# One subtraction and one scaling swap engines, and all five engines get a new order: hypergraph convolutions and masked attention on 64 graphs

## What was changed

- The low part of x1's transpose, `x1T_lo`, is computed by GpSimd, for all pairs but the last two, which stay on VectorE.
- The scaling of `hT` by the degrees' parts, `hb`, leaves GpSimd, where it was one 128x512 instruction a pair, for ScalarE, where it is four activations of 128x128.
- The order of the iterations changes on TensorE, ScalarE, VectorE and GpSimd, and so does the order ahead of the loop and behind it. On TensorE the last products of an iteration (node matrix, z, attention, sx) now stand at the head of the next, between and around `values`.

```diff
@@ -560,26 +560,26 @@
                           stop=True).then_inc(last_att_done, 1)
 
             def iteration(p):
+                z_transposed(p.back(5))
+                node_matrix(p.back(1))
                 values(p.back(5))
+                sx(p.back(1), 0)
+                attention(p.back(6))
+                sx(p.back(1), 1)
                 scores(p.back(5))
                 sh(p.back(2), 1)
                 sh(p.back(2), 0)
                 out1(p.back(1), 1)
                 out1(p.back(1), 0)
+                out2(p.back(2), 0)
                 out2(p.back(2), 1)
-                out2(p.back(2), 0)
-                node_matrix(p)
-                z_transposed(p.back(4))
-                attention(p.back(5))
-                sx(p, 0)
-                sx(p, 1)
 
 
             pe.wait_ge(warm_zeroed, 1)
             warm_up(9)
             pe.wait_ge(consts_set, 8)
+            node_matrix(pair(0))
             warm_up(2)
-            node_matrix(pair(0))
             sx(pair(0), 0)
             sx(pair(0), 1)
             m_transposed()
...
@@ -588,17 +588,17 @@
             out1(pair(0), 0)
             out1(pair(0), 1)
             node_matrix(pair(1))
-            beta_w2()
             sx(pair(1), 0)
             sx(pair(1), 1)
+            beta_w2()
             out1(pair(1), 0)
+            node_matrix(pair(2))
             out1(pair(1), 1)
-            node_matrix(pair(2))
             pe.wait_ge(mT_hi_ready, 2 * DC)
             pe.wait_ge(mT_lo_ready, 2 * DC)
             sh(pair(0), 1)
+            sh(pair(0), 0)
             bias_products()
-            sh(pair(0), 0)
             pe.wait_ge(w2g_hi_ready, HC)
             pe.wait_ge(w2g_lo_ready, HC)
             out2(pair(0), 1)
@@ -608,47 +608,49 @@
...
@@ -698,6 +700,18 @@
                     wait(act, hb_ready, p.back(1).number + 1)
                     wait(act, be_ready, p.number + 1)
                     act.activation(be_parts[:, :, 0:1], be[:, :].unsqueeze(2), ACT.Copy).then_inc(be_hi_ready, 1)
+
+            def edge_weights(p):
+                if p.exists():
+                    for g in range(G):
+                        wait(act, s_done[g], p.back(1).number + 1)
+                        wait(act, hT_ready[g], p.number + 1)
+                    wait(act, be_lo_ready, p.number + 1)
+                    for g in range(G):
+                        for part in range(2):
+                            last = act.activation(hb[:, g, part, 0:C], hT[:, g, :].bitcast(F32), ACT.Copy,
+                                                  scale=be_parts[:, g, part:part + 1].bitcast(F32))
+                    last.then_inc(hb_ready, 1)
 
             def copy_s_rest(p):
                 if p.exists():
...
@@ -823,56 +837,61 @@
 
             def iteration(p):
                 exponential(p.back(5))
+                first_row_rounded(p)
+                split_sh(p.back(2), 0)
                 normalise_x1(p.back(3))
                 edge_degree_rounded(p)
-                split_sh(p.back(2), 0)
                 split_x1T(p.back(4))
                 copy_values(p.back(5))
-                first_row_rounded(p)
                 relu(p.back(1), 1)
                 relu(p.back(1), 0)
+                edge_weights(p)
                 copy_s_rest(p)
                 copy_zT(p.back(4))
                 normalise_h(p.back(1), 1)
-                split_sx(p)
                 normalise_h(p.back(1), 0)
                 normalise_y(p.back(6))
+                split_sx(p)
                 split_sh(p.back(1), 1)
...
@@ -1084,18 +1103,13 @@
                     last.then_inc(x1_blocked, 1)
 
             def split_x1T(p):
-                if p.exists():
-                    s = p.slot % 2
-                    wait(dve, zT_done, p.back(2).number + 1)
-                    wait(dve, val_done, p.back(2).number + 1)
-                    wait(dve, x1T_hi_ready, p.number + 1)
-                    if by_pe(p):
-                        dve.tensor_tensor(x1T_lo[:, s], attn_bank(p)[:, :].rearrange("p (d g n) -> p d g n", d=DC, g=G),
-                                          x1T_hi[:, s].bitcast(F32), ALU.subtract).then_inc(x1T_lo_ready, 1)
-                    else:
-                        dve.tensor_tensor(x1T_lo[:, s].rearrange("p d g (a c) -> p (d g) a c", a=BLOCKS), by_feature(x1T[:, p.slot]),
-                                          x1T_hi[:, s].bitcast(F32).rearrange("p d g (a c) -> p (d g) a c", a=BLOCKS),
-                                          ALU.subtract).then_inc(x1T_lo_ready, 1)
+                s = p.slot % 2
+                wait(dve, zT_done, p.back(2).number + 1)
+                wait(dve, val_done, p.back(2).number + 1)
+                wait(dve, x1T_hi_ready, p.number + 1)
+                wait(dve, x1T_lo_ready, p.number)
+                dve.tensor_tensor(x1T_lo[:, s], attn_bank(p)[:, :].rearrange("p (d g n) -> p d g n", d=DC, g=G),
+                                  x1T_hi[:, s].bitcast(F32), ALU.subtract).then_inc(x1T_lo_ready, 1)
 
             def score_bias(p):
                 if p.exists():
...
@@ -1155,186 +1169,178 @@
                                   ALU.subtract, ALU.mult).then_inc(last_y_done, 1)
 
             def iteration(p):
+                score_bias(p.back(5))
+                attention(p.back(6))
+                statistics(p.back(6), ln3, 1)
+                split_sx(p.back(1))
+                statistics(p.back(6), ln3, 0)
                 incidence(p)
-                node_weights(p.back(1))
-                attention(p.back(6))
-                statistics(p.back(6), ln3, 0)
-                statistics(p.back(6), ln3, 1)
-                score_bias(p.back(5))
+                split_sh(p.back(2), 0)
+                first_conv(p.back(1), 1)
+                split_sh(p.back(2), 1)
+                first_conv(p.back(1), 0)
+                transpose_blocks(p.back(3))
+                second_conv(p.back(2), 0)
+                statistics(p.back(1), ln1, 1)
                 moments_can_start(p.back(6), ln3)
-                split_sx(p.back(1))
-                split_sh(p.back(2), 1)
+                statistics(p.back(1), ln1, 0)
+                second_conv(p.back(2), 1)
                 moments(p.back(6), ln3)
-                transpose_blocks(p.back(3))
-                first_conv(p.back(1), 1)
-                split_sh(p.back(2), 0)
-                split_x1T(p.back(4))
-                statistics(p.back(1), ln1, 1)
-                first_conv(p.back(1), 0)
-                second_conv(p.back(2), 1)
+                moments_can_start(p.back(1), ln1)
+                statistics(p.back(2), ln2, 0)
+                moments(p.back(1), ln1)
                 statistics(p.back(2), ln2, 1)
-                statistics(p.back(1), ln1, 0)
-                moments_can_start(p.back(1), ln1)
                 add_s(p, 1)
+                moments_can_start(p.back(2), ln2)
                 add_s(p, 0)
-                moments(p.back(1), ln1)
-                second_conv(p.back(2), 0)
-                statistics(p.back(2), ln2, 0)
-                moments_can_start(p.back(2), ln2)
+                moments(p.back(2), ln2)
                 shift_h(p.back(1))
-                moments(p.back(2), ln2)
+                node_weights(p)
...
@@ -1368,15 +1374,15 @@
                     pool.tensor_tensor(be_parts[:, :, 1:2], be[:, :].unsqueeze(2), be_parts[:, :, 0:1].bitcast(F32),
                                        ALU.subtract).then_inc(be_lo_ready, 1)
 
-            def edge_weights(p):
-                if p.exists():
-                    for g in range(G):
-                        wait(pool, s_done[g], p.back(1).number + 1)
-                        wait(pool, hT_ready[g], p.number + 1)
-                    wait(pool, be_lo_ready, p.number + 1)
-                    pool.tensor_tensor(hb[:, :, :, 0:C], hT[:, :, :].bitcast(F32).unsqueeze(2).to_broadcast([P, G, 2, C]),
-                                       be_parts[:, :, :].bitcast(F32).unsqueeze(3).to_broadcast([P, G, 2, C]),
-                                       ALU.mult).then_inc(hb_ready, 1)
+            def split_x1T(p):
+                if p.exists():
+                    s = p.slot % 2
+                    wait(pool, zT_done, p.back(2).number + 1)
+                    wait(pool, val_done, p.back(2).number + 1)
+                    wait(pool, x1T_hi_ready, p.number + 1)
+                    pool.tensor_tensor(x1T_lo[:, s].rearrange("p d g (a c) -> p (d g) a c", a=BLOCKS), by_feature(x1T[:, p.slot]),
+                                       x1T_hi[:, s].bitcast(F32).rearrange("p d g (a c) -> p (d g) a c", a=BLOCKS),
+                                       ALU.subtract).then_inc(x1T_lo_ready, 1)
 
             def rsqrt(p, mv, mv_done, eps, ve, ve_done, rstd, rstd_done):
 
@@ -1465,9 +1471,9 @@
                 edge_degree_rest(p)
                 residual(p.back(2))
                 first_row_rest(p)
+                split_x1T(p.back(4))
+                weigh(p.back(5))
```

(203 more changed lines are left out.)

30 lines of the change are left out of this document (10 added, 20 removed).

## The program it belongs to

```python
def reference(x, adj, W1, b1, gamma, beta, W2, b2, Wq, bq, Wk, bk, Wv, bv):
    # x [64, 128, 256], adj [64, 128, 128]; W1 [512, 256], W2 [256, 512], Wq, Wk, Wv [256, 256]
    def hypergraph_conv(x, adj, W, b):
        H = (adj != 0).astype(x.dtype)
        w = adj.reshape(N, -1)[:, :C]                     # first row of adj
        xw = einsum('ncd,hd->nch', x, W)
        Dn = einsum('nce,ne->nc', H, w);  Dn = where(Dn > 0, 1.0 / Dn, 0.0)
        Be = H.sum(axis=1);               Be = where(Be > 0, 1.0 / Be, 0.0)
        m = Be[:, :, None] * einsum('nce,nch->neh', H, xw)
        return Dn[:, :, None] * einsum('nce,neh->nch', H, m) + b
    h = relu(hypergraph_conv(x, adj, W1, b1))
    h = layer_norm(h, gamma, beta)
    x1 = layernorm(x + hypergraph_conv(h, adj, W2, b2) + x)
    query, keyt, value = x1 @ Wq.T + bq, x1 @ Wk.T + bk, x1 @ Wv.T + bv
    weight = adj * exp(einsum('bqd,bkd->bqk', query, keyt))
    weight = weight / sum(weight, axis=2, keepdims=True)
    return layernorm(x1 + einsum('bqk,bkd->bqd', weight, value))
```

## Baseline

| What | Value |
|---|---|
| Time, median of 3 runs | 467.46 us (466.9 to 468.12) |
| The profiled execution | 468.19 us, span 465.3 us |
| TensorE busy, weight loads busy | 444.5 us, 414.1 us |
| VectorE, ScalarE, GpSimd busy | 389.4 us, 305.2 us, 344.9 us |
| L1049, VectorE: h_pre from the first convolution, mean of one | 728 ns |
| L721, ScalarE: h_relu, mean of one | 633 ns |
| L721, ScalarE idle before it, ended by VectorE at L1049 | 57.9 us in 31 waits |
| First matmul L422 (node matrix) of pair 0, of pair 31 | 5.7 us, 418.9 us |

### Its profile

The page is one execution under the profiler, slowest core; times in us unless marked ns, Lnnn a source line. Parts: engine busy times, 40 slices in busy tenths (PEclk is TensorE's granted clock), DMA queues, the critical chain, the costliest instruction groups (busy, mean ns, idle before and its releaser), DMA issues.

```text
span 465.3 us, 12446 instructions
## 1 busy us (share of the span) xinstructions
PE 444.5 (96%) x3194; PEld 414.1 (89%) x3194; DVE 389.4 (84%) x1297; ACT 305.2 (66%) x717; POOL 344.9 (74%) x621
## 2 busy tenths in 40 slices
PE   8888999999999999999999999999999999999994
PEld 7688999989889899989999889998999999999983
DVE  4789788898888888889888889889888888988855
ACT  3556656657766667775767776666776666777673
POOL 3457778778778678777777868877877877788654
PEclk9899999999999999999999999999999999999998
DMA  8304221333222333321333222233222233222102
GB/s 249 114 1 120 63 92 59 114 115 101 95 78 74 109 113 103 100 79 57 112 113 113 94 75 82 87 113 113 95 97 86 77 98 115 104 85 76 59 35 90
DMA packets 41793, 43.66 MB, mean 94 GB/s; under 512 B 4896, under 2 KB 28960, under 8 KB 41760
## 3 DMA queue, kind: packets, MB, share of 16 engines
q1 hardware_dynamic: 41472, 43.28, 28.9%
q10 hardware_dynamic: 288, 0.00, 0.0%
HBM read 27.01 MB, written 16.25 MB: 93 GB/s over the span
## 4 chain that ended last, share of the span: by engine, by line
PE 74%; DVE 11%; issue 8%; ACT 3%; POOL 1%; DVEq 1%; ACTq 0%; POOLq 0%
PE bank L376 16%; PE bank L377 15%; PE bank L378 15%; PE bank L453 10%; PE bank L430 6%; PE bank L523 5%; PE bank L534 5%; DVE h_pre L1049 2%; PE bank L422 2%; DVE ln_stats L1018 2%; DVE sh_lo L1064 1%; ACT x L796 1%; DVE x_blocks L1082 1%; PE bank L383 1%; DVE y_pre L1118 1%
## 5 line engine op out<-in xcount | busy, mean ns | idle before, releaser
L721 ACT ACTIVATE h_relu<-h_pre 128x512 f32<-128x512 f32 x64 | 40.3, 633 | 58.5 <-DVE h_pre L1049 57.9
L376 PE MATMUL bank<-w2g_hi,sh_hi 128*128 128x256 f32 x256 | 72.4, 283 | 1.1 <-DVE sh_lo L1064 1.1
L377 PE MATMUL bank<-w2g_lo,sh_hi 128*128 128x256 f32 x256 | 71.9, 281 | 0.0
L378 PE MATMUL bank<-w2g_hi,sh_lo 128*128 128x256 f32 x256 | 71.8, 280 | 0.0
L1386 POOL TENSOR_TENSOR ln_rstd<-ln_ve,neg_half 128x2 f32<-128x2 f32 x95 | 66.0, 695 | 7.4
L728 ACT ACTIVATE h_norm<-h_relu,ln_shift,ln_rstd 128x512 f32<-128x512 f32 x64 | 51.5, 809 | 20.4 <-DVE ln_shift L1057 20.4
L453 PE MATMUL bank<-s_mat,h_norm 128*128 128x128 f32 x512 | 63.1, 276 | 0.2 <-ACT h_norm L728 0.2
L453 PEld LDWEIGHTS bank<-s_mat,h_norm 128*128 128x128 f32 x512 | 60.1, 192 | 0.5 <-ACT h_norm L728 0.4
L376 PE MATMUL bank<-w1T_hi,sx_hi 128*128 128x512 f32 x128 | 53.8, 421 | 6.5 <-issue 4.4
L735 ACT ACTIVATE sh_hi<-bank 128x512 fp32r<-128x512 f32 x64 | 38.0, 595 | 20.4 <-PE bank L453 20.3
L377 PE MATMUL bank<-w1T_lo,sx_hi 128*128 128x512 f32 x128 | 51.1, 400 | 0.0
(11 more groups left out here) (125 smaller groups left out, 1354.7 us busy)
## 6 DMA issues: line engine op xcount, KB each, us to landing
x_in<-in_x_dram SPq DMA_DIRECT2D x32, 256.0 KB, 2.7
out_dram<-y SPq DMA_DIRECT2D x31, 256.0 KB, 2.1
x_dram<-x_blocks SPq DMA_DIRECT2D x30, 256.0 KB, 2.0
x1T<-x_dram SPq DMA_DIRECT2D x120, 64.0 KB, 2.0
adj_in<-in_adj_dram SPq DMA_DIRECT2D x32, 128.0 KB, 2.2
adjT<-in_adj_dram SPq DMA_DIRECT2D x32, 128.0 KB, 2.5
w1T<-in_L_gnn_W_dram SPq DMA_DIRECT2D x2, 256.0 KB, 3.7
w2T<-in_L_gnn_W_dram SPq DMA_DIRECT2D x1, 512.0 KB, 6.6
```

Of the source, the lines that this page charges most:

```text
L376: pe.matmul(psum, hi, r_hi, start=start, stop=False)
L377: pe.matmul(psum, hi, r_lo, start=False, stop=False)
L378: return pe.matmul(psum, lo, r_hi, start=False, stop=stop)
L721: act.activation(h_relu[:, g, :], h_pre[:, g, :], ACT.Relu).then_inc(relu_done[g], 1)
```

## Measured

Faster: a run takes 2.9% less time than it did.

The changed kernel takes 453.66 us (median of 4 runs, 452.83 to 453.94) against 467.18 us for the kernel before in the same series: ratio 0.9707, 95% interval 0.9684 to 0.973. The profiled execution has a span of 452.0 us, against 465.3 us.

The account below looks back on a forecast made before the run. TensorE, busy 96% of the span, was taken as the bound. Steady idle time (2 to 3 us), prologue (1 us) and tail (0 to 1 us) gave about 4 us together: 463.5 us, range 458 to 470.

Parts of the forecast that it names:

- TensorE bounds the kernel: Whole kernel: TensorE is busy 96% of the span, matmuls don't change, so a new order can win only idle time.
- the steady term of the sum: Steady pairs: of some 7 to 9 us of TensorE idle time, 0.3 us in each of 28 pairs, 2 to 3 us go.
- A third to a half of the idle time will go: Steady pairs: the share of TensorE's 7 to 9 us of idle time expected to vanish, 2 to 3 us.
- VectorE's relief: Taking the low part of x1's transpose off VectorE, the fullest helper: 25.5 us in all or 0.85 us a pair.
- The prologue wins 1 us: Ahead of the loop: a 1.6 us wait is covered, a new one of about 1 us opens; 1 us won.
- The two waits that the forecast named: Prologue: 1.6 us for the rounded first product, now covered by the beta product; about 1 us new for the node matrix.
- The tail gives 0 to 1 us: End of the kernel, where TensorE is idle 7.3 us in the last 25.3 us: 0 to 1 us won.
- GpSimd neutral, as it trades a scaling for a subtraction: GpSimd gives up a 1.34 us scaling for a subtraction estimated at 1.3 us: nothing gained or lost.
- ScalarE has room: ScalarE takes four activations, 1.1 us a pair, from 305 to about 340 us; 58 us of waits before relu leave room.
- The forecast's danger: Scaled incidence matrix late on ScalarE: node matrix and first product stall some 0.2 us in each of 28 pairs, 472 us.

## Afterwards

### Why the prediction was wrong

**The main cause of the outcome.** TensorE waited for VectorE at two places in a pair: the first convolution for `sx_lo`, the low part of its input (0.40 us in the mean), and the second node matrix for `u`, the scaled second convolution with the residual, whose bank it overwrites (0.24 us). Both waits are gone after the change, and the period of a pair falls from 13.82 us to 13.20 us, and TensorE's records show no idle time from 60 to 420 us. Two things do it together. With the new orders alone, both moves undone, the kernel took 460.0 us and the wait for `sx_lo` was gone, that for `u` not. With x1's low part alone put back on VectorE in the changed kernel it took 458.85 us, so that move is worth 5.2 us beside the orders. With VectorE's subtraction cut to two columns in the old orders (the kernel then leaves out most of the low part of x1's transpose for 28 pairs) it took 459.41 us, the wait for `u` was gone and that for `sx_lo` not. The changed kernel, with both, takes 453.66 us, against 467.18 us before.

**"TensorE bounds the kernel": right, and read in a way that hid the gain.** The forecast took TensorE's idle time, 2.3 us in 100 us or 0.3 us a pair, for the whole that an order can win. The wait was 0.62 us a pair. A matmul's record is longer than its step in the stream: the 16 matmuls ahead of the first convolution are shown to last 1.95 us, and the next starts after 1.70 us where nothing holds it. Up to 0.25 us of each wait is thus counted as busy. This is the first half of the step that failed, the steady term of the sum: 2 to 3 us were forecast for it, and from pair 4 to pair 31 the kernel won 14.4 us. The idle time was read too small by a factor of two; the share of it that would go is the other half. The Trainium skill, page Perfetto Trace Analysis, section Identifying the Most-Contended Engine, says that matmul busy time is not a good measure of how close a kernel is to its limit, since matmuls are pipelined, and names the kernel's useful operations as a share of the peak and the busy share of weight loads instead. The trace agrees: weight loads were busy 91.45 us in 100 us before and 94.84 us after, a rise of 3.4 us, where matmul busy time rose by 2.3 us and the period fell by 4.5%.

**"A third to a half of the idle time will go": wrong.** All of it went from 60 to 420 us, the part counted as busy with it. This is the other half of the failed step. The forecast had counted VectorE's relief as real but put no price on it, though VectorE was the only engine for which TensorE still waited at either place, and had 86.67 us of work in 100 us in a fixed order. In 6 of its 30 times the subtraction that left VectorE had run into GpSimd's scaling and taken 1.49 us or more in place of 0.68 us, and behind it the node matrices took 0.83 to 0.92 us, where 0.24 us is the length without a wait.

**"The prologue wins 1 us": wrong in sign.** With the same work behind it, the end of `out2` ahead of the node matrix of pair 4, TensorE is 1.3 us later than before (49.90 against 48.61 us). The two waits that the forecast named did change its way: TensorE's idle time before the first convolution of pair 1 fell from 1.64 to 0.38 us, and 0.85 us opened ahead of the product behind the node matrix. By its own terms that is 0.6 us and not 1. The second convolution of pair 0 still starts level, at 26.77 us against 26.60 us, so the loss comes behind it, and its cause stays open. The place of one stretch at a lower granted clock also differs, 0.52 from 17.5 to 21 us before and 0.59 from 27 to 30.5 us after.

**"The tail gives 0 to 1 us": right.** With the same work behind it, the end is 0.2 us shorter.

**GpSimd neutral, as it trades a scaling for a subtraction: right.** The subtraction takes 1,297 ns there (1.3 us was estimated), in place of 1,337 ns for the scaling; GpSimd's busy time went from 344.9 to 337.1 us.

**ScalarE has room: right in the new order only.** The four activations take 1.27 us a pair (389 ns in the group), not 1.1 us, and end 1.25 us ahead of the node matrix. The forecast's danger, that the scaled matrix comes late on ScalarE behind relu, is real in the old order: with both moves and the old orders the kernel took 498.05 us, and the node matrix stood 1.3 us a pair behind `out2`. Two things prevent it in the new orders: `z_transposed` puts 1.4 us of matmuls between the second convolution (`out2`) and the node matrix, and the scaled matrix is ready 1.1 us earlier, 2.95 us after the start of `out2` in place of 4.08 us. The moves need the orders, and the orders of the engines need each other: TensorE's new order alone made 534.82 us, and there VectorE, which asks for graph 1 first where TensorE now makes graph 0 first, stands still 1.2 us a pair.

**Left open.** How much of the orders' share is due to one engine's order wasn't shown, since the two partial orders that ran each bring waits of their own: two small edits, `z_transposed` ahead of the node matrix on TensorE and `sx_lo` earlier on VectorE, made 482.55 us, and TensorE's new order alone 534.82 us. That the scaling had to leave GpSimd so that GpSimd could take the subtraction wasn't tried either.

### What to carry to other kernels

When engines run strictly in order, read the waits of the bounding engine from start to start against the shortest length of the same stretch, and not from its idle time; a wait that is shorter than the tail of a pipelined record doesn't show. Price a relief of a helper by the waits that end right behind that helper's work, even if the bounding engine seems 96% busy. And an order is a matter of all engines at once: a part of a good order, or good moves in the wrong order, cost here 16 to 67 us where the whole won 13.5 us.

### What the runs showed of the hardware that was not expected

**GpSimd and VectorE hold each other up.** With VectorE's `x1T_lo` cut to two columns, GpSimd's scaling fell from 1,337 to 1,056 ns, though nothing was changed in it. The trace of that kernel, GpSimd and VectorE in order of time:

```profile
246.79 0.15 DVE L1098 TENSOR_TENSOR x1T_lo<-x1T,x1T_hi 128x2 fp32r<-128x2 f32 x1
246.92 1.04 POOL L1382 TENSOR_TENSOR hb<-hT,be_parts 128x512 fp32r<-128x512 f32 x1
...
260.23 1.03 POOL L1382 TENSOR_TENSOR hb<-hT,be_parts 128x512 fp32r<-128x512 f32 x1
260.32 0.95 DVE L1098 TENSOR_TENSOR x1T_lo<-x1T,x1T_hi 128x2 fp32r<-128x2 f32 x1
```

A subtraction of two columns, which takes 0.15 us at 246.79 us, takes 0.95 us when it starts 0.09 us after GpSimd's scaling, and both end together. In the kernel before, the full subtraction took 1.49 to 1.58 us in the six pairs where it started behind the scaling, and 0.68 to 0.73 us in the others, 849 ns in the mean; where it started first, it was the scaling that took up to 1.54 us in place of 1.04 us. `sx_lo`, of as many elements but with one input from PSUM, took 690 ns. The Trainium skill, page SBUF — State Buffer, section Who interferes with whom, says that a VectorE instruction with two inputs in SBUF contends with a GpSimd instruction that reads SBUF, and that the order of issue decides who is blocked. The trace agrees: it is the later of the two that grew. Taking this subtraction off VectorE thus gave back more than the 0.68 us that it takes undisturbed.

**A scaled copy on ScalarE isn't as cheap as the copy of nearly the same shape.** 128x128 from SBUF with a scale per partition took 389 ns (groups, mean), 128x130 from PSUM without one 277 ns in the same kernel. Which of the two differences costs it wasn't separated.
